# Second cross attention of a fused two-layer kernel: queries selected by TensorE instead of stacked by DMA, and a reordered entry

**Profile.** How to read it: one execution, slowest core, us unless ns; L and a number is a source line. 1 busy time by engine, 2 the same in 40 slices (tenths; PEclk the granted TensorE clock), 3 DMA queues, 4 the chain that set the end, 5 groups by cost and what they waited for, 6 DMA issues and landing times. The chain is left out here.

```text
span 1029.9 us, 19976 instructions
## 1 busy us (share of the span) xinstructions
PE 926.9 (90%) x6422; PEld 724.5 (70%) x6422; DVE 631.3 (61%) x1810; ACT 516.0 (50%) x981; POOL 341.8 (33%) x366
## 2 busy tenths in 40 slices
PE   1999999999999999788999999983599989998994
PEld 0876777777777756557999999973467767776764
DVE  4445566667666556674565555664447777878762
ACT  3455353543535332013565565641367777777771
POOL 1000102231404030353444444446454646464000
PEclk9999999999999999998999999996579999999986
DMA  8998011212111020185666766737425345534400
GB/s 248 104 229 313 23 42 32 74 47 58 63 42 65 20 82 1 39 307 165 208 208 212 222 203 208 210 101 191 82 67 124 99 97 132 132 97 87 99 4 20
DMA packets 104477, 122.54 MB, mean 119 GB/s; under 512 B 12369, under 2 KB 91761, under 8 KB 104417
## 3 DMA queue, kind: packets, MB, share of 16 engines
q1 hardware_dynamic: 87008, 94.95, 35.0%
q0 software_dynamic: 6144, 16.34, 5.2%
q10 hardware_dynamic: 11264, 10.49, 2.9%
HBM read 80.13 MB, written 42.05 MB: 119 GB/s over the span
## 5 line engine op out<-in xcount | busy, mean ns | idle before, releaser
L916 ACT ACTIVATE a_probs<-a_scores 128x1024 f32<-128x1024 f32 x64 | 65.5, 1025 | 119.5 <-PE a_pv L1063 98.0
L2108 ACT ACTIVATE area<-area,c_max_neg 128x256 f32<-128x256 f32 x256 | 116.8, 510 | 15.7 <-DVE c_max_neg L2010 12.9
L2010 DVE CUSTOM_DVE_ANT_0 area<-c_scores,rel_bias 128x256 f32<-128x256 f32 x256 | 97.1, 420 | 42.1 <-issue 13.0
L2247 PE MATMUL c_turn<-ident,area 128*128 128x128 f32 x512 | 88.8, 299 | 11.6 <-ACT area L2108 10.8
L726 DVE TENSOR_SCALAR a_probs<-a_probs 128x1024 f32<-128x1024 f32 x64 | 44.5, 695 | 81.7 <-ACT a_probs L916 80.8
L2247 PEld LDWEIGHTS c_turn<-ident,area 128*128 128x128 f32 x512 | 57.2, 147 | 40.4 <-issue 21.2
L1550 PE MATMUL m_h<-m_xeT_hi,m_w_hi 128*128 128x320 f32 x256 | 80.0, 313 | 2.8 <-DVE m_xeT_lo L1409 2.7
L1286 POOL TENSOR_TENSOR m_w_lo<-m_w,m_w_hi 128x512 fp32r<-128x512 f32 x32 | 41.3, 1291 | 116.9 <-ACT m_w_hi L1442 115.4
L1551 PE MATMUL m_h<-m_xeT_lo,m_w_hi 128*128 128x320 f32 x256 | 79.6, 311 | 0.0
L1552 PE MATMUL m_h<-m_xeT_hi,m_w_lo 128*128 128x320 f32 x256 | 79.6, 311 | 0.0
L2238 PE MATMUL c_scores<-c_kS,c_qS 64*128 64x256 f32 x256 | 66.4, 344 | 14.3 <-DMA c_qS<-scratch_parts 12.6
(11 more groups left out here) (299 smaller groups left out, 2532.6 us busy)
## 6 DMA issues: line engine op xcount, KB each, us to landing
m_w<-in_L_ffn_w SPq DMA_DIRECT2D x96, 256.0 KB, 3.8
scratch_xe<-area SPq DMA_DIRECT2D x40, 256.0 KB, 3.5
m_xe<-scratch_xe SPq DMA_DIRECT2D x32, 256.0 KB, 2.6
scratch_oe<-m_oe ACTq DMA_DIRECT2D x32, 256.0 KB, 4.1
c_kS<-scratch_parts SPq DMA_DIRECT2D x64, 128.0 KB, 4.7
c_qS<-scratch_parts SPq DMA_DIRECT2D x64, 64.0 KB, 2.1
scratch_rel<-a_oT SPq DMA_DIRECT2D x1, 4088.0 KB
a_spread_own<-scratch_rinv SPq DMA_DIRECT2D x14, 256.0 KB, 3.9
```

The lines of the kernel that those rows point to most:

```text
L916: nc.scalar.activation(probs[:, g % 2], ps_scores[:, g % 2], ACT.Exp, scale=SC).then_inc(exp_ready, 1)
L2010: nc.vector.tensor_tensor_reduce(s_neg[:, h % 2, t, :], ps_scores[:, h % 2, t, :], rel_bias[:, h, (1 - t) * P:(1 - t) * P + S], 1.0, 3.0e3 ...
L2108: nc.scalar.activation(probs[:, h % 2, t, :], s_neg[:, h % 2, t, :], ACT.Exp, bias=max_neg[:, h % 2, t:t + 1], scale=-1.0).then_inc(probs_ ...
L2247: ins = nc.tensor.transpose(ps_turn[:, h % 2, tk, tq * P:(tq + 1) * P], probs[:, h % 2, tq, tk * P:(tk + 1) * P], ident[:])
```

**Timings so far.**

- median of 3 runs: 1033.59 us (1026.87 to 1036.09)
- the profiled execution: its own time, its span: 1031.68 us, 1029.9 us
- busy share: TensorE, VectorE, ScalarE, GpSimd: 90%, 61%, 50%, 33%
- TensorE busy, 15 to 40 us: 17.25 of 25 us
- TensorE busy, 40 to 60 us and 60 to 80 us: 18.17 and 20.00 of 20 us
- TensorE busy, 720 to 750 us, at a granted clock of 0.50: 18.03 of 30 us
- TensorE busy, 840 to 870 us, at 1.00: 28.44 of 30 us
- ScalarE and VectorE busy, 840 to 870 us: 22.87 and 23.92 of 30 us
- query weights, first on the queue: issued at 6.25 us, landed 5.5 us later
- context of batch 0 turned, ScalarE starts on it: 16.3 us

**Task.**

```python
x = x + tanh(g_xattn[0]) * xattn0(layernorm(x), ctx)   # q, k, v = lat @ Wq, split(ctx_n @ Wkv); softmax(clip(qk/8)) v @ Wo + bo
x = x + tanh(g_ffn[0]) * moe(layernorm(x))             # 32 experts, top 4, plus a shared expert
x = x + tanh(g_xattn[1]) * xattn1(layernorm(x), ctx)   # softmax(q k / 4 + rel_bias) v @ Wo + bo
x = x + tanh(g_ffn[1]) * (layernorm(x) @ sign(W).T)
```

**Patch.** Three parts. In the entry, the key weights are loaded ahead of the query weights, the split in high and low parts is done in ten pieces (four for keys, four for queries, two for values), the key projections come first, and the bias table's padded copy lies in the memory of the spread reciprocals (`spread_own`) in place of a buffer of outputs; its store to memory and the zeroing of the experts' input are issued later. At the end of the first attention, one product of the shared expert (z11) is computed after the last sums. In the second attention, the queries are no longer stored and stacked by DMA; two more uses (q2 and q3) let TensorE select the other half, and the semaphore counts follow.

```diff
@@ -486,7 +486,7 @@
 
         w_rows = [a.rearrange("p (c n) -> p c n", c=C) for a in
                   (qT1[:].rearrange("p m s -> p (m s)"), probs[:].rearrange("p a b t s -> p (a b t s)"), v1[:].rearrange("p t h d -> p (t h d)"))]
-        relpad = oT_own[1][0:H1, 0:2, :].rearrange("p m s -> p (m s)")[:, 0:4 * P - 1]
+        relpad = spread_own[0:H1, 0:2, :].rearrange("p m s -> p (m s)")[:, 0:4 * P - 1]
         bo_row = prep[:, 2, :]
         wg_rows = prep[0:E, 3, :]
 
@@ -549,7 +549,7 @@
 
         USES_LAST = (("logits", -2, 0), ("h00", 0, 0), ("h01", 0, 0), ("j00", 0, 1), ("j01", 0, 1), ("z00", 0, 2), ("z01", 0, 2),
                      ("h10", 0, 3), ("h11", 0, 3), ("y0", -1, 4), ("j10", 0, 4), ("y1", -1, 5), ("j11", 0, 5), ("places", -2, 5),
-                     ("z10", 0, 6), ("z11", 0, 6), ("xf", -1, 6), ("logits", -1, 7))
+                     ("z10", 0, 6), ("xf", -1, 6), ("logits", -1, 7))
         HIDDEN = [n for n, _, _ in USES_LAST if n[0] in "hj"]
 
         act_t = qT0[:].rearrange("p m s -> p (m s)")[:, H0 * D0:].rearrange("p (m s) -> p m s", m=2)
@@ -557,7 +557,12 @@
         gated = v0[:].rearrange("p t h d -> p (t h d)").rearrange("p (g m s) -> p g m s", g=2, m=2)
 
         HEAD = ("ctx", "lat")
-        FIRST = ("ctx", "lat", "q0", "k0", "q1", "k1", "q2", "k2", "q3", "k3", "v0", "v1", "v2", "v3")
+        FIRST = ("ctx", "lat", "k0", "k1", "k2", "k3", "q0", "q1", "q2", "q3", "v0", "v1", "v2", "v3")
+
+        PIECES = [(1, slice(256 * i, 256 * (i + 1))) for i in range(4)] + [(0, slice(256 * i, 256 * (i + 1))) for i in range(4)] \
+            + [(2, slice(512 * i, 512 * (i + 1))) for i in range(2)]
+
+        BETWEEN = ("z11",)
         LATE = ("r0", "r1", "r2", "r3", "y0", "y1")
 
         def uses_at(b, j):
@@ -566,7 +571,7 @@
 
 
         where = {}
-        for i, use in enumerate([(n, 0) for n in FIRST] + [u for b in range(B) for j in range(PAIRS) for u in uses_at(b, j)] + [(n, LAST) for n in LATE]):
+        for i, use in enumerate([(n, 0) for n in FIRST] + [u for b in range(B) for j in range(PAIRS) for u in uses_at(b, j)] + [(n, LAST) for n in BETWEEN + LATE]):
             where[use] = (i % 2, i // 2)
 
         nth = {}
@@ -612,25 +617,30 @@
                 sp.dma_start(gates[:, 2 * i:2 * i + 2], v.partition_broadcast(P)).then_inc(params_loaded, 16)
             sp.dma_start(wg_rows, wg).then_inc(params_loaded, 16)
             sp.dma_start(rel_in[:], rel).then_inc(params_loaded, 16)
-            for n, w in enumerate((Wq, Wkv[:, 0:INNER], Wkv[:, INNER:2 * INNER])):
+            for n, w in ((1, Wkv[:, 0:INNER]), (0, Wq), (2, Wkv[:, INNER:2 * INNER])):
                 sp.dma_start(w_rows[n], w.rearrange("(c p) n -> p c n", p=P)).then_inc(w_loaded[n], 16)
             sp.wait_ge(cn_ready, T)
             load(1)
             sp.dma_start(wo[:], Wo.rearrange("(j p) n -> p j n", p=P)).then_inc(wo_loaded, 16)
+            sp.wait_ge(cn_ready, T * 2)
+            load(2)
+            sp.wait_ge(tables_ready, 6)
+            sp.dma_start(scratch_rel, relpad.unsqueeze(1).to_broadcast([H1, P, 4 * P - 1])).then_inc(scratch_stored, 16)
             for w, rows in ((sw1, s1), (sw3, s3), (sw2, s2)):
                 sp.dma_start(rows, w.rearrange("(c p) n -> p c n", p=P)).then_inc(shared_loaded, 16)
-            sp.wait_ge(tables_ready, 6)
-            sp.dma_start(scratch_rel, relpad.unsqueeze(1).to_broadcast([H1, P, 4 * P - 1])).then_inc(scratch_stored, 16)
             for b in range(B):
-                if b + 2 < B:
+                if b and b + 2 < B:
                     sp.wait_ge(cn_ready, T * (b + 2))
                     load(b + 2)
                 if b >= 1:
                     spread(b - 1)
                 if b == 0:
                     sp.wait_ge(scratch_stored, 16)
-                    sp.wait_ge(consts_ready, 3)
-                    for j in range(ZERO_DMAS):
+                if b in (1, 2):
+
+                    if b == 1:
+                        sp.wait_ge(consts_ready, 3)
+                    for j in range((b - 1) * ZERO_DMAS // 2, b * ZERO_DMAS // 2):
                         rows = scratch_xe[j * P * ZR:(j + 1) * P * ZR, :]
                         sp.dma_start(rows.rearrange("(p r) d -> p (r d)", p=P), zeros).then_inc(zeroed, 16)
             sp.wait_ge(zeroed, 16 * ZERO_DMAS)
@@ -835,26 +845,33 @@
                     if 4 <= j <= 6 and b + 2 < B:
                         front(b + 2, j - 3)
 
+            def low_piece(i):
+                n, at = PIECES[i]
+                dve.wait_ge(w_hi, i + 1)
+                nc.vector.tensor_tensor(w2[n][1][:, :, at], w_rows[n][:, :, at], w2[n][0][:, :, at].bitcast(F32), ALU.subtract).then_inc(w_lo, 1)
+
             router.on_vector(dve)
             dve.wait_ge(consts_ready, 5)
             nc.vector.memset(ones_at[:], 1.0).then_inc(tables_ready, 1)
             dve.wait_ge(tables_ready, 1)
             nc.vector.memset(ones_at[:, 0:TWOS - 1], 0.0).then_inc(tables_ready, 1)
             nc.vector.memset(ones_at[:, TWOS:2 * TWOS - 1], 0.0).then_inc(tables_ready, 1)
+            for step in range(4):
+                front(0, step)
+            low_piece(0)
+            take("ctx", 0)
+            low_piece(1)
+            take("lat", 0)
             dve.wait_ge(gates_ready, 1)
             nc.vector.tensor_scalar(bo_g[:], bo_row, tgates[:, 0:1], None, ALU.mult).then_inc(tables_ready, 1)
             dve.wait_ge(tables_ready, 4)
-            for step in range(4):
-                front(0, step)
-            take("ctx", 0)
-            take("lat", 0)
+            low_piece(2)
             nc.vector.memset(relpad, 0.0).then_inc(tables_ready, 1)
             dve.wait_ge(tables_ready, 5)
             lead = P + P // 2 - 1
             nc.vector.tensor_scalar(relpad[:, lead:lead + WIDTH + 1], rel_in[:], -1.0, None, ALU.mult).then_inc(tables_ready, 1)
-            for n in range(3):
-                dve.wait_ge(w_hi, n + 1)
-                nc.vector.tensor_tensor(w2[n][1][:], w_rows[n], w2[n][0][:].bitcast(F32), ALU.subtract).then_inc(w_lo, 1)
+            for i in range(3, len(PIECES)):
+                low_piece(i)
             for step in range(4):
                 front(1, step)
             for g in range(2):
@@ -866,6 +883,8 @@
             nc.vector.tensor_copy(pick.rearrange("p (r s) d -> p s r d", s=4),
                                   ident[:].rearrange("p (s r) -> p s r", s=4)[:, :, 0:TWOS].unsqueeze(3).to_broadcast([P, 4, TWOS, D0])).then_inc(tables_ready, 1)
             reciprocals(LAST)
+            for name in BETWEEN:
+                take(name, LAST)
             with_bias(LAST)
             for name in LATE:
                 if name == "y0":
@@ -918,8 +937,6 @@
             def outputs(b, j):
                 act.wait_ge(pv_ready, PAIRS * b + j + 1)
                 o = oT_late[:, j - OWN, :] if j >= OWN else oT_own[b % 2][:, j, :]
-                if (b, j) == (1, 0):
-                    act.wait_ge(scratch_stored, 16)
                 nc.scalar.copy(o, pair_o).then_inc(o_out, 1)
 
             def slot(b):
@@ -940,13 +957,21 @@
             nc.scalar.activation(tgates[:], gates[:], ACT.Tanh).then_inc(gates_ready, 1)
             act.wait_ge(wg_turned, 1)
             nc.scalar.copy(router.wgT, ps_work[:, 1, 0:C * E].rearrange("p (c e) -> p c e", c=C)).then_inc(router.wgT_ready, 1)
+            def high_piece(i):
+                n, at = PIECES[i]
+                act.wait_ge(w_loaded[n], 16)
+                nc.scalar.copy(w2[n][0][:, :, at], w_rows[n][:, :, at]).then_inc(w_hi, 1)
+
+            high_piece(0)
+            high_piece(1)
             take("ctx", 0)
             take("lat", 0)
-            for n in range(3):
-                act.wait_ge(w_loaded[n], 16)
-                nc.scalar.copy(w2[n][0][:], w_rows[n]).then_inc(w_hi, 1)
-            for name in FIRST[2:]:
+            for i in range(2, 6):
+                high_piece(i)
+            for i, name in enumerate(FIRST[2:]):
                 take(name, 0)
+                if 6 + i < len(PIECES):
+                    high_piece(6 + i)
             exp(0)
             exp(1)
             for b in range(B):
@@ -976,7 +1001,7 @@
                     src, w = {"q": ("lat", w2[0]), "k": ("ctx", w2[1])}[name[0]]
                     pe.wait_ge(front_lo, 2 * b + ("ctx", "lat").index(src) + 1)
                     if b == 0:
-                        pe.wait_ge(w_lo, {"q": 1, "k": 2}[name[0]])
+                        pe.wait_ge(w_lo, {"k": 1, "q": 5}[name[0]] + int(name[1]))
                     for i in range(2):
                         m = 2 * int(name[1]) + i
                         for c in range(C):
@@ -986,7 +1011,7 @@
                 elif name[0] == "v":
                     pe.wait_ge(front_lo, 2 * b + 1)
                     if b == 0:
-                        pe.wait_ge(w_lo, 3)
+                        pe.wait_ge(w_lo, 9 + int(name[1]) % 2)
                     t, half = divmod(int(name[1]), 2)
                     for c in range(C):
```

(30 more changed lines are left out.)

**Forecast.** TensorE was taken to bound the kernel almost everywhere the change acts. Entry 5.5, shared expert's product 1.5, later batches 1.5 and second attention's start 2, less 1.5 for ScalarE, gave 9 us: 1024.5 us, 1016 to 1032 (8 in 10).

**After the run.** Run time went down by 1.3%.

The changed kernel took 1020.6 us (median of 7 runs, 1015.16 to 1020.94) against 1032.49 us (7 runs of the kernel before, beside it). The medians lie 11.9 us apart. The ratio taken over the runs is 0.9871, with a 95% interval of 0.9841 to 0.9901: about 13.3 us less (10.2 to 16.4). The profiled execution took 1020.6 us, with a span of 1018.5 us.

What follows compares the result with a forecast made beforehand.

Steps and rivals of the forecast that it cites:

- the entry: Kernel start: key weights loaded first and split in quarters let TensorE's projections start at about 19 us; 5.5 us gained.
- ScalarE's extra copies: Second attention: two more copies per batch, 0.48 us each, delay exponentials that TensorE waits for; 1.5 us given back.
- the shared expert's product: End of first attention: one product of 1.86 us moves into TensorE's 2.75 us wait for reciprocals; 1.5 us gained.
- the predicted 19: Kernel start: key projections can begin at about 19 us with the key matrix loaded first and split in quarters.
- The start of the second attention: First batch: two selections and their copies, about 2.4 us at half clock, replace a 4.5 us wait; 2 us gained.
- The batches of the second attention: Seven later batches: 8.1 us of waits for stacked queries saved, 6.6 us of selections added; 1.5 us gained.
- The slower outcome that the prediction had allowed for: Query copies hold back exponentials in surrounding head pairs, 2 us more per batch, and the entry's gain is lost: about 1041 us.

**Why the prediction was right, and which step was mis-sized.**

It had forecast 1024.5 us, 9 us less; the kernel took 1020.6 us, with a ratio of 0.9871 (about 13.3 us less, 10.2 to 16.4). Time and direction were right. One term of the sum, the entry, was much too small. The price of ScalarE's extra copies was too small as well, the gain from the shared expert's product didn't show, and one effect, the clock, was missing.

**The main cause is the entry: TensorE starts its first projection at 15.91 us in place of 24.92, and has no long gap behind it.** The lead is 9.2 us at the first scores and still 8.6 us at the last scores of the first attention. With only the second attention's part of the change undone, the kernel still ran at a ratio of 0.9884 (0.9832 to 0.9937) to the kernel before; with only the second attention's part made, at 0.9969 (0.9948 to 0.9989).

**The mis-sized term: the entry, 5.5 us predicted, 9.0 us measured at the first projection.** The prediction took the gain from splitting the key weights in quarters, and kept the moment fixed at which the context of batch 0 is turned (16.3 us). It passed over three lines of the diff: the product of the output bias with the gate's tanh moves behind batch 0's layer norms. VectorE had waited 6.72 us for the tanh before it began the statistics at 9.50 us. Moving these lines alone took the first projection from 24.92 to 19.68 us, and the time to a ratio of 0.9935 (0.9895 to 0.9975). Putting them back into the changed kernel brought the start from 15.91 to 19.42 us, within half a microsecond of the predicted 19. So the mechanism that was named was sized well, and a second one beside it was missed. By the Trainium skill (PSUM — Partial Sum Buffer, Engine vs sequencer instructions), VectorE's queue is strictly first in, first out; the trace agrees, since statistics that can start at 4.2 to 4.5 us when nothing stands ahead of them stood for 5 us behind a product that nothing needed yet.

**The start of the second attention: 2 us predicted, 2.1 us measured.** From batch 0's normed input to the first scores 11.8 us for 13.9, in every kernel with keys alone stacked.

**The batches of the second attention: nothing predicted (8.1 us of waits saved, 6.6 us of selections added, 1.5 us given back to ScalarE).** At full clock this is about what happened: five later batches average 34.14 us for 34.35. The waits for stacked queries went to zero. The selections doubled, 64 for 32 of each part, as the changed kernel's rows for this tile show (ns min, median and max of one, first and last start in us):

```profile
L2227 PE MATMUL c_work<-c_q_hi,selq_hi x64: 276/283/579, 724.0 to 965.5; 128*128 128x256 f32 x64
L2227 PE MATMUL c_work<-c_q_lo,selq_lo x64: 276/278/420, 724.3 to 965.6; 128*128 128x256 f32 x64
```

TensorE's waits for exponentials rose from 10.8 to 14.4 us, 3.6 us for the predicted 1.5. The slower outcome that the prediction had allowed for, in which ScalarE's copies cost 2 us more per batch, did not come.

**What the sum lacked: the clock.** Three of the six kernels traced stacked queries by DMA. All three ran a stretch or two of the second attention's batches at half clock, after it had risen to full; none of the three with keys alone did. From the first to the last cast of the normed inputs, less the first batch, the former took 205.3, 206.8 and 210.4 us, the latter 203.5 to 203.7. (Behind the batches all six run partly at half clock.) In the kernel before, it was here (windows; the columns end with TensorE's granted clock, DMA share and GB/s):

```profile
753.00:763.00 10.00, 8.23 (x64) 5.94 (x62) 5.50 (x24) 7.07 (x17) 9.05 (x6) 1.00 0.32 94
763.00:770.00 7.00, 6.82 (x36) 4.55 (x36) 3.02 (x13) 4.10 (x10) 0.55 (x1) 0.51 0.07 18
770.00:800.00 30.00, 28.57 (x228) 22.31 (x227) 22.96 (x87) 23.68 (x54) 12.65 (x16) 1.00 0.47 110
```

and in the changed kernel the clock stays up:

```profile
745.00:775.00 30.00, 26.69 (x218) 19.71 (x216) 18.43 (x80) 23.45 (x54) 15.58 (x15) 1.00 0.13 38
775.00:980.00 205.00, 194.48 (x1580) 151.88 (x1579) 156.24 (x583) 159.59 (x357) 89.06 (x87) 1.00 0.36 82
```

The executions without a trace say the same. The mean granted clock of the whole kernel was below 0.955 in 11 of the 30 executions of kernels with queries stacked by DMA that were measured for the experiments, and in none of the 22 with keys alone (0.957 to 0.964), the changed kernel's seven among them. With only the second attention's part made, ten executions lay within 3.3 us of each other (1028.38 to 1031.61 us), where 18 of the kernel before spread over 12.4 us from the same lowest time. So this part of the change gains at least in part by cutting off the slow executions; how much of the 2.1 us at its start reaches the end can't be told from them.

Why the clock falls is only in part shown. In two of the four stretches TensorE had just waited 2.45 and 2.75 us for stacked queries, the two longest of the 14 such waits at full clock; behind the other twelve, up to 2.28 us, the clock stayed up. Ahead of the other two stretches, the one above and one at the same place of another kernel with stacked queries, TensorE had paused for ScalarE by 0.77, 0.49 and 0.68 us at most, and two more kernels, the changed one among them, have the same three pauses there without a fall. What brought the clock down there stays open. By the Trainium skill (TensorE: Matmul & The Clock Gate, HAM oscillation — how this bites in real kernels), waits for DMA between groups of matmuls can return the clock to its lower level, so that the work behind them runs slow as well; the two stretches behind the longest waits agree, and the two others show that it can fall without such a wait.

**The shared expert's product: 1.5 us predicted, not settled.** The wait for the reciprocals fell from 2.75 to 0.66 us. But the moved product had also filled time ahead, where a wait grew from 1.32 to 2.47 us, which the prediction did not count. The last output products of the first attention end 2.3 us closer to the last scores, and 1.5 us of that is the product behind the reciprocals, which ran partly at half clock before (5.38 us) and at full clock after (3.88 us). From the last scores to the first expert's input it took 68.6 us before and 68.5 after: nothing of it arrived. This stretch took 66.7 to 71.6 us over six traces, with different stretches at half clock, so a gain of 1.5 us can be neither seen nor excluded. It wasn't tried alone. Neither were the order of the weights without the split, the bias table's new place and the later zeroing.

**What to carry to other kernels.**

Before sizing a new order of work at a kernel's start, list what each in-order engine does first and what it waits for there: a small product that nobody needed yet, placed ahead of the statistics, held back the start of the busiest engine by 5.2 us. Where that engine is busy without long gaps afterwards, a lead won at the start lasts: 9.0 us at the first projection were still 8.6 us at the last scores of the first attention, nearly 400 us later. When two changes shorten the same start, expect less than their sum (5.2 and 5.5 us gave 9.0 here), because another wait comes to the front. And compare the spread of many executions as well as one trace: replacing a wait for DMA by work on the busy engine was about even at full clock here, and still came out 3.2 us ahead by the ratio, with the executions at a low clock gone.

**What the runs showed of the hardware.**

TensorE's clock fell from 2.4 to 1.2 GHz four times in the batches of the second attention, and stayed there for about 7 to 10 us. Twice this came behind a wait of 2.45 or 2.75 us, after 20 us and more in which the engine had been busy over nine tenths of the time; twelve waits of 0.59 to 2.28 us left the clock up. Twice it came without a pause over 0.8 us, after 10 us in which the engine had been busy for 8.2 and 8.1 us; in another kernel 10 us with 8.1 us busy and the same pauses left the clock up.

The two falls behind a wait made batches of 39.3 and 38.3 us, where the kernel before took 35.3 us for the same batch with a wait of 2.28 us and no fall: 3 to 4 us. The two others made batches of 35.1 us, where a third kernel with queries stacked by DMA had no fall and took 32.1 us: 3 us. The kernels with keys alone were steady instead: from the third batch on theirs took 34.07 to 34.17 us in three traces.
